# Attention with 64-row tiles of two heads apart, or with zero-padded block-diagonal operands of 128 rows

## The chip, the cores and the metric

The kernel runs on one core of one Trainium2 chip. The metric is the device time of one execution in microseconds (us); the kernel before has a median of 2174.85 us over 3 runs. All tensors are float32 in memory. Engines are called by the profile's names: PE (TensorE matmul), PEld (its weight loads), DVE (VectorE), ACT (ScalarE), POOL (GpSimd), SP (SyncE). L720 is line 720 of the kernel before.

## What is computed

Four conditioned layers on x, brought to 64 sequences of T = 64 tokens with 256 features: a transformer block with 16 heads of 64, one with 16 heads of 16 and SwiGLU, one with 16 heads of 16, GELU and a gated branch, and a low-rank layer. The change lies wholly in the attention of the first layer:

```python
# x: 64 sequences of 64 tokens, 256 features; HEADS, DH = 16, 64; INNER = 1024
qkv = x @ W_qkv
q, k, v = jnp.split(qkv, 3, axis=-1)
q = q.reshape(Bq, Tq, HEADS, DH)
k = k.reshape(Bq, Tq, HEADS, DH)
v = v.reshape(Bq, Tq, HEADS, DH)
attn = jnp.einsum('bqhd,bkhd->bhqk', q, k) * scale
attn = jax.nn.softmax(attn, axis=-1)
out = jnp.einsum('bhqk,bkhd->bqhd', attn, v).reshape(Bq, Tq, INNER)
return out @ W_out + b_out
```

## The kernel before

Tokens lie in the free dimension, features in the 128 partitions. The 4096 tokens are cut into 8 chunks of 512 (8 sequences each). The first layer's attention, `attention0`, handles per chunk 8 pairs of heads; one pair in one chunk is a step, so that there are 64 steps. Chunks 0 to 5 are three rounds of a hardware loop over two chunks; the order of work within a step is written by hand on each engine, and the engines meet at semaphores. A step's number within its chunk is j. The body of a chunk runs j = 2 to 7 and then j = 0 and 1 of the next chunk, the "tail".

PE in a step, in this order:

1. the S block (L720), scores of this step's pair: for each of 8 sequences and each of 2 heads one product of 64x64x64, float32, which is 16 matmuls. A head's 64 features are one half of the partitions (`rows`), a sequence's 64 tokens one half of the output partitions, so that four matmuls stand in four quarters of the array;
2. four transposes of the last step's softmax weights (L729) into bank TRA, then four transposes of the attention output of the step before that (L743) into bank TRB;
3. the projections of Q and K for the next pair (L439 to L441, twelve matmuls of 512 columns, with float32 split in a high and a low part) into banks BK[0] and BK[1];
4. the O block (L761), softmax weights by V, 16 matmuls of the same kind as the S block;
5. six matmuls with W_out (the "WO" matmuls, again L439 to L441, into tile O2);
6. in every second step the V block (L610): V for two pairs, 32 matmuls of 128 rows, 64 columns of weights and 128 moving columns, whose output lies alternately in the lower and the upper 64 partitions, into BK[0] and then BK[1];
7. in some steps a mean (L342, or L334 and L335) for the norm of a later chunk.

A float32 matmul is two records in the trace, a split one and a transpose are one record each.

S and O share the two banks of S2: head a = 0 is in bank 0, a = 1 in bank 1, and each bank holds S in its lower half and O in its upper half. So each block waits until DVE has read both what stood in its own half and what stands in the other: the S block waits for `s_sub` (the last S has been read) and `o_sb` (the last O), and the O block for `o_sb` and for `s_sub` of this step's S.

DVE in a step: the maximum of S (L897), S minus maximum (L900), the sum of the exponentials (L906), its reciprocal (L908), the low part OL of the transposed output (L911), which PE needs for the WO matmuls, and O times reciprocal (L919, tile Ot). After a V block it copies the second half of V (L637). At the ends of some steps stand parts of the norm of later chunks: at j = 2 L370 to L378, at j = 4 L360, at j = 5 L386, in the tail L365 and the residual L450.

ACT in a step: copies of the transposes (L818, L822), the exponential (L825), the copies of Q (L619) and K (L621) out of BK, and of the first half of V (L629). POOL has only parts of the norm, and the residual.

Of the kernel before, what the change touches and what calls it, by code (L numbers as in the profile page):

```python
# [7 lines left out]
ACT = mybir.ActivationFunctionType  # L8
# [5 lines left out]
P = 128  # L14
# [37 lines left out]
def cond_stack_kernel(nc, io):  # L52
    ctx = ExitStack()
    with ctx:
# [436 lines left out]
        def attention0(st, nxt):  # L491
            if True:
                fr, nf, wt = st.front, nxt.front, nxt.weights
                WQK, WO, WV = st.WQK, st.WO, st.WV
                TRA, TRB = BK[2], BK[3]
                S = S2[:, :, 0:TL * T].rearrange("p a (t k) -> p a t k", k=T)
                O = S2[:, :, TL * T:2 * TL * T].rearrange("p a (t d) -> p a t d", d=DH0)
# [5 lines left out]
                KT = [work.take(f"KT0_{i}", [P, CH]) for i in range(2)]  # L503
                VP = [work.take(f"VP0_{i}", [P, CB, 2, DH0]) for i in range(2)]
# [72 lines left out]
                def pe_proj(pe, G, jj, c, p, first):  # L577
# [21 lines left out]
                def pe_v(pe, G, jj, c, p):  # L599

                    for hf in range(2):
                        if hf == 0:
                            pe.wait_ge(q_sb.h, q_sb.at(G + 1))
                        else:
                            pe.wait_ge(ka_sb.h, ka_sb.at(G + 1))
# [9 lines left out]
                def act_proj(act, G, jj, c):  # L615
# [5 lines left out]
                    nc.scalar.activation(KT[jj % 2][:], BK[1][:], ACT.Copy).then_inc(ka_sb.h, 1)  # L621

                def act_v(act, jj, c):
                    if jj % 2 == 0:
                        gr = c * 4 + jj // 2
                        act.wait_ge(v_ps.h, v_ps.at(2 * gr + 1))
                        if not (isinstance(gr, int) and gr < 2):
                            act.wait_ge(o_ps.h, o_ps.at(2 * gr - 2))
                        nc.scalar.activation(VP[(jj // 2) % 2][:, 0:4], BK[0][:].rearrange("p (b r d) -> p b r d", b=4, r=2), ACT.Copy).then_inc(va_sb.h, 1)  # L629

                def dve_v(dve, jj, c):
                    if jj % 2 == 0:
                        gr = c * 4 + jj // 2
                        dve.wait_ge(v_ps.h, v_ps.at(2 * gr + 2))
                        if not (isinstance(gr, int) and gr < 2):
# [22 lines left out]
                with nc.Block() as block:  # L658
# [23 lines left out]
                    def _(pe):  # L682
# [1442 lines left out]
```

## Time and profile before

| | |
|---|---|
| median of 3 runs | 2174.85 us |
| the runs | 2174.85, 2163.29, 2175.49 us |
| the profiled execution: its time / its span | 2174.85 / 2173.0 us |
| granted clock of TensorE, mean | 0.959 |
| busy over the span: PE, PEld, DVE, ACT, POOL | 1923.1, 1488.1, 1320.1, 998.8, 817.1 us |
| S blocks (L720), first and last record start | 58.1 and 622.0 us |
| O blocks (L761), first and last record start | 73.6 and 628.6 us |

The span is the time from the first to the last instruction on the core; 1.85 us of the profiled execution's time lie outside it. Matmuls are pipelined, and the end of one in the trace is modelled: the next may start before it. So PE's costs are best read as distances from start to start.

### The profile page before, as it was taken

How to read it: one execution, taken by the hardware profiler on the slowest of the kernel's cores; microseconds unless marked ns; L12 is line 12 of the kernel's file. 1: busy time of each engine (PE TensorE's matmuls, PEld its weight loads, DVE VectorE, ACT ScalarE, POOL GpSimd, SP SyncE). 2: the span in 40 equal slices, each digit the busy share in tenths (PEclk: the TensorE clock that was granted, in tenths of full speed). 3: DMA queues.
4: the chain of work that ended last, by engine and by line, in shares of the span. 5: the costliest groups of instructions: out<-in, count | busy, mean ns of one | idle time of the engine just before them, and what ended most of it. 6: DMA issues, size and time to landing. Idle time of an engine off the chain costs nothing. (4 is left out here: it accounts for less than half of the span.)

```text
span 2173.0 us, 44682 instructions
## 1 busy us (share of the span) xinstructions
PE 1923.1 (89%) x17318; PEld 1488.1 (68%) x17318; DVE 1320.1 (61%) x2026; ACT 998.8 (46%) x1693; POOL 817.1 (38%) x733
## 2 busy tenths in 40 slices
PE   5999999999979997678887899969999889988897
PEld 3678777877867775466666677747676667776674
DVE  3454555455545554688878566757888745544554
ACT  2434433443346664456656333324555556653232
POOL 1210211021113434667777233456777633340000
PEclk7999999999999999899989999999999999999998
DMA  5100000000020000000000000010000000003222
GB/s 178 69 2 2 2 2 2 2 2 2 2 64 1 0 0 18 27 2 3 2 1 2 27 0 0 0 40 2 2 0 2 1 30 0 0 1 117 76 68 78
DMA packets 25884, 44.97 MB, mean 21 GB/s; under 512 B 3952, under 2 KB 11952, under 8 KB 25584
## 3 DMA queue, kind: packets, MB, share of 16 engines
q1 hardware_dynamic: 25712, 42.48, 5.9%
q8 instruction: 132, 2.16, 0.4%
q14 instruction: 40, 0.33, 0.0%
HBM read 36.18 MB, written 6.29 MB: 20 GB/s over the span
## 5 line engine op out<-in xcount | busy, mean ns | idle before, releaser
L1165 DVE TENSOR_TENSOR Glb<-Gfb,Ghb 128x512 fp32r<-128x512 f32 x176 | 164.3, 943 | 101.3 <-ACT Ghb L1116 99.6
L321 POOL TENSOR_TENSOR Tm<-Dv,MOD 128x512 f32<-128x512 f32 x96 | 110.5, 1171 | 248.7 <-DVE Dv L378 159.9
L439 PE MATMUL bank<-HH,W1b 128*128 128x512 f32 x448 | 185.0, 413 | 13.6 <-PEq L1445 7.3
L439 PE MATMUL O<-Ghb,W2b 128*128 128x512 f32 x352 | 144.1, 409 | 49.5 <-DVE Glb L1165 47.8
L440 PE MATMUL bank<-HL,W1b 128*128 128x512 f32 x448 | 178.0, 397 | 0.0
L441 PE MATMUL bank<-HH,W1b 128*128 128x512 f32 x448 | 177.9, 397 | 0.0
L459 POOL TENSOR_TENSOR spare<-RT 128x1 f32<-128x1 f32 x32 | 6.5, 202 | 414.9 <-DVE RT L450 414.9
L310 POOL TENSOR_TENSOR XS<-Tm 128x512 f32<-128x512 f32 x48 | 68.0, 1416 | 221.2 <-ACT Tm L276 221.1
L441 PE MATMUL O<-Ghb,W2b 128*128 128x512 f32 x352 | 138.6, 394 | 0.0
L440 PE MATMUL O<-Glb,W2b 128*128 128x512 f32 x352 | 138.3, 393 | 0.0
L1596 ACT ACTIVATE PTa<-bank 128x512 f32<-128x512 f32 x128 | 69.8, 594 | 126.2 <-PE bank L1476 126.1
L439 PEld LDWEIGHTS O<-Ghb,W2b 128*128 128x128 f32 x352 | 66.3, 188 | 83.1 <-DVE Glb L1165 64.9
L610 PEld LDWEIGHTS bank<-WV,H 128*64 128x64 f32 x2048 | 111.5, 137 | 11.7 <-issue 11.6
L610 PE MATMUL bank<-WV,H 128*64 128x128 f32 x2048 | 119.2, 275 | 0.0
L1115 ACT ACTIVATE Gfb<-bank,bias_cols 128x512 f32<-128x512 f32 x128 | 87.8, 686 | 60.9 <-PE bank L441 55.7
L637 DVE COPY VP<-bank 128x512 f32<-128x512 f32 x32 | 22.1, 692 | 148.1 <-PE bank L610 148.1
L439 PEld LDWEIGHTS bank<-HH,W1b 128*128 128x128 f32 x448 | 86.8, 194 | 36.1 <-issue 18.0
L439 PE MATMUL bank<-HH,WQK 128*128 128x512 f32 x256 | 106.8, 417 | 4.2 <-DVE HL L386 4.2
L1322 PE MATMUL bank<-WQKa,HH 128*128 128x512 f32 x256 | 91.2, 439 | 20.1 <-PEq L1043 9.2
L818 ACT ACTIVATE PT<-bank 128x512 f32<-128x512 f32 x64 | 38.3, 599 | 148.1 <-PE bank L729 147.9
L328 POOL TENSOR_TENSOR H<-Tm,MOD 128x512 f32<-128x512 f32 x96 | 100.5, 1068 | 11.9 <-POOL Tm L321 10.6
L440 PEld LDWEIGHTS bank<-HL,W1b 128*128 128x128 f32 x448 | 86.8, 194 | 21.5 <-issue 3.3
(255 smaller groups left out, 5215.0 us busy)
## 6 DMA issues: line engine op xcount, KB each, us to landing
w<-l_w_dram SPq DMA_DIRECT2D x33, 256.0 KB, 3.5
wm<-w_mods_dram SPq DMA_DIRECT2D x6, 768.0 KB, 6.1
X<-xT_dram SPq DMA_DIRECT2D x16, 256.0 KB, 6.7
out_dram<-XO SPq DMA_DIRECT2D x8, 512.0 KB, 2.7
W2b_f<-l_w_dram SPq DMA_DIRECT2D x11, 256.0 KB, 5.2
WQK_f<-l_wqk_dram SPq DMA_DIRECT2D x8, 256.0 KB, 8.8
W1b_0f<-l_w_dram SPq DMA_DIRECT2D x8, 256.0 KB, 3.6
WV<-l_wv_dram SPq DMA_DIRECT2D x1, 1024.0 KB, 10.5
```

Of the source, the lines that this page charges most:

```text
L310: nc.gpsimd.tensor_tensor(XS[:], Tm[:, 0], Tm[:, 1], ALU.add).then_inc(f_ss.h, 1)
L321: nc.gpsimd.tensor_tensor(Tm[:, k].rearrange("p (b t) -> p b t", t=T), Dv[:, k].rearrange("p (b t) -> p b t", t=T), m, ALU.mult).then_inc( ...
L328: last = nc.gpsimd.tensor_tensor(H32[p][:, k].rearrange("p (b t) -> p b t", t=T), Tm[:, k].rearrange("p (b t) -> p b t", t=T), m, ALU.add)
L439: nc.tensor.matmul(out, w_lo_ap, x_hi, start=first, stop=False)
L440: nc.tensor.matmul(out, w_hi_ap, x_lo, start=False, stop=False)
L441: return nc.tensor.matmul(out, w_hi_ap, x_hi, start=False, stop=last)
L610: last = nc.tensor.matmul(BK[hf][h2 * T:(h2 + 1) * T, b * P:(b + 1) * P], H32[p][:, k, bb * T:(bb + 1) * T], WV[:, k, h2, jj:jj + 2, :], s ...
L818: nc.scalar.activation(PT[(j + 1) % 2][:].rearrange("p t q -> p (t q)"), TRA[:], ACT.Copy).then_inc(pt_sb.h, 1)
L1115: nc.scalar.activation(Gf[m % 2][:], src, ACT.Gelu, bias=bias(0, m))
L1165: nc.vector.tensor_tensor(Gl[m % gb][:], gf, Gh[m % gb][:].bitcast(F32), ALU.subtract).then_inc(g_lo.h, 1)
L1322: last = nc.tensor.matmul(QKB[:], (HH, HL)[xp][p][:, k, t * P:(t + 1) * P], WQK[wp][:, k], start=(i == 0 and k == 0), stop=(i == 2 and k = ...
L1596: nc.scalar.activation(PT[:, 4 * i:4 * i + 4].rearrange("p r q -> p (r q)"), bank[:], ACT.Copy).then_inc(pt_sb.h, 1)
```

## The change

S and O get a bank of S2 each: S bank 0, O bank 1. K is stored as `KB`, for each sequence a block-diagonal operand: head 0 in partitions 0 to 63 and the first 64 columns, head 1 in partitions 64 to 127 and the last 64 columns, the rest zero. V is stored in the same way as `VB`. One matmul of 128 rows, 64 columns of weights and 128 moving columns then does both heads of a sequence, and a block has 8 matmuls where it had 16. The zeros are written once, by four memsets on POOL at the start of the stage. The waits on the other half of a bank go: `o_sb` and the increment of `s_go` ahead of the S block, `s_sub` and `s_go` ahead of the O block. ACT writes the lower partitions of KB and VB, DVE the upper ones, each with instructions of 64 partitions by 512 elements: DVE has a new copy in every step (`dve_proj`), and both engines have two copies after a V block where each had one. PE waits for the DVE copies too.

```diff
-                TRA, TRB = BK[2], BK[3]
-                S = S2[:, :, 0:TL * T].rearrange("p a (t k) -> p a t k", k=T)
-                O = S2[:, :, TL * T:2 * TL * T].rearrange("p a (t d) -> p a t d", d=DH0)
+                TRA, TRB, S, O = BK[2], BK[3], S2[:, 0, :], S2[:, 1, :]
...
-                KT = [work.take(f"KT0_{i}", [P, CH]) for i in range(2)]
-                VP = [work.take(f"VP0_{i}", [P, CB, 2, DH0]) for i in range(2)]
+                KB = [work.take(f"KB0_{i}", [P, CB, 2, T]) for i in range(2)]
+                VB = [work.take(f"VB0_{i}", [P, CB, 2, 2, DH0]) for i in range(2)]
...
                     if not first:
                         if jj % 2:
-                            pe.wait_ge(va_sb.h, va_sb.at(gr + 1))
+                            pe.wait_ge(va_sb.h, va_sb.at(2 * gr + 1)); pe.wait_ge(vd_sb.h, vd_sb.at(2 * gr + 1))
...
                             if jj % 2:
-                                pe.wait_ge(vd_sb.h, vd_sb.at(gr + 1))
+                                pe.wait_ge(va_sb.h, va_sb.at(2 * gr + 2)); pe.wait_ge(vd_sb.h, vd_sb.at(2 * gr + 2))
                             else:
-                                pe.wait_ge(ka_sb.h, ka_sb.at(G))
+                                pe.wait_ge(ka_sb.h, ka_sb.at(G)); pe.wait_ge(kd_sb.h, kd_sb.at(G))
...
-                    nc.scalar.activation(KT[jj % 2][:], BK[1][:], ACT.Copy).then_inc(ka_sb.h, 1)
+                    nc.scalar.activation(KB[jj % 2][0:T, :, 0, :], BK[1][0:T, :].rearrange("p (b t) -> p b t", t=T), ACT.Copy).then_inc(ka_sb.h, 1)
...
+                def dve_proj(dve, G, jj, c):
+                    dve.wait_ge(k_ps.h, k_ps.at(G + 1))
+                    if not (isinstance(G, int) and G < 2):
+                        dve.wait_ge(s_ready.h, s_ready.at(G - 1))
+                    nc.vector.tensor_copy(KB[jj % 2][T:P, :, 1, :], BK[1][T:P, :].rearrange("p (b t) -> p b t", t=T)).then_inc(kd_sb.h, 1)
 
                 def dve_v(dve, jj, c):
                     if jj % 2 == 0:
                         gr = c * 4 + jj // 2
-                        dve.wait_ge(v_ps.h, v_ps.at(2 * gr + 2))
-                        if not (isinstance(gr, int) and gr < 2):
-                            dve.wait_ge(o_ps.h, o_ps.at(2 * gr - 2))
-                        nc.vector.tensor_copy(VP[(jj // 2) % 2][:, 4:8], BK[1][:].rearrange("p (b r d) -> p b r d", b=4, r=2)).then_inc(vd_sb.h, 1)
+                        for hf in range(2):
+                            dve.wait_ge(v_ps.h, v_ps.at(2 * gr + hf + 1))
+                            if not (isinstance(gr, int) and gr < 2):
+                                dve.wait_ge(o_ps.h, o_ps.at(2 * gr - 2))
+                            nc.vector.tensor_copy(VB[(jj // 2) % 2][T:P, 4 * hf:4 * hf + 4, :, 1, :],
+                                                  BK[hf][T:P, :].rearrange("p (b r d) -> p b r d", b=4, r=2)).then_inc(vd_sb.h, 1)
...
-                                pe.wait_ge(q_sb.h, q_sb.at(g + 1)); pe.wait_ge(ka_sb.h, ka_sb.at(g + 1))
+                                pe.wait_ge(q_sb.h, q_sb.at(g + 1)); pe.wait_ge(ka_sb.h, ka_sb.at(g + 1)); pe.wait_ge(kd_sb.h, kd_sb.at(g + 1))
                                 pe.wait_ge(s_sub.h, s_sub.at(g))
-                                pe.wait_ge(o_sb.h, o_sb.at(g - 1))
-                                pe.sem_inc(s_go.h, 1)
                                 for t in range(TL):
                                     for b in range(2):
                                         bb = 2 * t + b
-                                        for a in range(2):
-                                            rows = slice(a * T, (a + 1) * T)
-                                            last = nc.tensor.matmul(S[b * T:(b + 1) * T, a, t], Q[j % 2][rows, bb * T:(bb + 1) * T],
-                                                                    KT[j % 2][rows, bb * T:(bb + 1) * T], start=True, stop=True)
+                                        last = nc.tensor.matmul(S[b * T:(b + 1) * T, t * P:(t + 1) * P], Q[j % 2][:, bb * T:(bb + 1) * T],
+                                                                KB[j % 2][:, bb].rearrange("p a t -> p (a t)"), start=True, stop=True)
                                 last.then_inc(s_ready.h, 1)
...
                                 pe.wait_ge(o_sb.h, o_sb.at(g - 1))
-                                if more or not tail:
-                                    pe.wait_ge(s_sub.h, s_sub.at(g + 1))
-                                pe.sem_inc(s_go.h, 1)
...
                             if ahead:
                                 cn, jn, pn = nxt(c, j, p)
+                                dve_proj(dve, g + 1, jn, cn)
                             if weights:
                                 dve.wait_ge(o_ps.h, o_ps.at(g))
...
                     def _(pool):
+                        for i in range(2):
+                            nc.gpsimd.memset(KB[i][:], 0.0).then_inc(step_p.h, 1)
+                            nc.gpsimd.memset(VB[i][:], 0.0).then_inc(step_p.h, 1)
                         fr.pool_ss(pool, 0)
```

The O block changes as the S block does (`VB` for `VP`), `act_v` as `dve_v`, and DVE's L897, L900 and L919 read the same 512 elements from one bank. Everything else, the later layers too, is as before.

On PE, in a step of the loop without a V block, this stands from the S block to the transposes, before:

```order
L711 REGISTER_ALU
L720 MATMUL S<-KT_1_258,Q_1_256 64x64 [waits o_sb,s_sub,q_sb,ka_sb]
L720 MATMUL S<-KT_1_258,Q_1_256 64x64 x15
L729 MATMUL bank<-ident,SP_0_261 128x128 [waits pt_sb,p_exp]
L729 MATMUL bank<-ident,SP_0_261 128x128 x3
```

and now, with KB the padded K:

```order
L719 REGISTER_ALU
L724 MATMUL S<-KB_1_258,Q_1_256 64x128 [waits kd_sb,s_sub,ka_sb,q_sb]
L724 MATMUL S<-KB_1_258,Q_1_256 64x128 x7
L733 MATMUL bank<-ident,SP_0_261 128x128 [waits pt_sb,p_exp]
L733 MATMUL bank<-ident,SP_0_261 128x128 x3
```

Sixteen matmuls have become eight of twice the rows and twice the columns; the wait for `o_sb` went and one for `kd_sb`, DVE's copy of K, came.

On DVE, in the steps j = 2 and 3 of the loop's first chunk, this stands from OL of the one to Ot of the other, before:

```order
L911 TENSOR_TENSOR OL_267<-bank,OH_266 128x512 [waits ot_hi]
L919 TENSOR_TENSOR Ot_265<-S,rs_270 128x512 [waits ot_ps,p_rec,o_ps]
L369 REGISTER_ALU
L370 SCALAR_TENSOR_TENSOR V_183<-V_182 128x512 [waits f_rs]
L372 TENSOR_TENSOR V_183<-V_183,V_181 128x512 [waits f_n1]
L374 SCALAR_TENSOR_TENSOR V_183<-V_183,V_182 128x512 [waits f_n2]
L378 TENSOR_TENSOR Dv<-Dv,V_183 128x1024 [waits f_n3]
```

and now, with the copy to KB between them:

```order
L913 TENSOR_TENSOR OL_267<-bank,OH_266 128x512 [waits ot_hi]
L632 REGISTER_ALU
L635 COPY KB_1_258<-bank 64x8x64 [waits s_ready,k_ps]
L922 TENSOR_TENSOR Ot_265<-S,rs_270 128x512 [waits ot_ps,p_rec,o_ps]
L369 REGISTER_ALU
L370 SCALAR_TENSOR_TENSOR V_183<-V_182 128x512 [waits f_rs]
L372 TENSOR_TENSOR V_183<-V_183,V_181 128x512 [waits f_n1]
L374 SCALAR_TENSOR_TENSOR V_183<-V_183,V_182 128x512 [waits f_n2]
L378 TENSOR_TENSOR Dv<-Dv,V_183 128x1024 [waits f_n3]
```

The new copy stands behind OL, which PE's WO matmuls wait for, and ahead of Ot and of the norm's four instructions.

## Rows read from the trace of the kernel before

**Rows 1.** Busy time of each engine in one stretch of the stage.
```profile
core 0: us, PE busy (x) PEld busy (x) DVE busy (x) ACT busy (x) POOL busy (x), PEclk, DMA share, GB/s
200.00:300.00 100.00, 96.45 (x1354) 78.14 (x1350) 51.51 (x85) 39.65 (x69) 15.43 (x13) 0.98 0.01 2
```

**Rows 2.** Groups of PE's instructions by line, 100 to 780 us: busy, mean ns.
```profile
L610 PE MATMUL bank<-WV,H 128*64 128x128 f32 x1856 | 107.7, 274 | 0.0
...
L761 PE MATMUL S<-VP,PT 64*64 64x64 f32 x1952 | 42.4, 224 | 2.5 <-DVE SP L900 1.7 <-ACT PT L818 0.3 <-issue 0.2
```

**Rows 3.** Timeline of PE over one step: start us, us, engine, line, records.
```profile
322.99 0.69 PE L761 MATMUL S<-VP,PT 64*64 64x64 f32 x32
323.62 0.50 PE L439 MATMUL O<-OH,WO 128*128 128x512 f32 x1
...
325.21 3.71 PE L610 MATMUL bank<-WV,H 128*64 128x128 f32 x64
328.85 0.69 PE L720 MATMUL S<-KT,Q 64*64 64x64 f32 x32
329.48 0.66 PE L729 MATMUL bank<-ident,SP 128*128 128x128 f32 x4
329.97 0.60 PE L743 MATMUL bank<-ident,Ot 128*128 128x128 f32 x4
```

**Rows 4.** Timeline of PE, 328.7 to 329.0 us, records under way, and another V block.
```profile
328.43 0.49 PE L610 MATMUL bank<-WV,H 128*64 128x128 f32 x5
...
359.18 3.71 PE L610 MATMUL bank<-WV,H 128*64 128x128 f32 x64
362.82 0.50 PE L334 MATMUL bank<-FB,mean_w 128*128 128x512 f32 x1
```

**Rows 5.** Timeline of PE and DVE at j = 3 of a chunk, from the norm on.
```profile
372.60 0.69 DVE L370 SCALAR_TENSOR_TENSOR V<-V 128x512 f32<-128x512 f32 x1 [0.47 <-ACT V L290]
372.89 0.69 PE L720 MATMUL S<-KT,Q 64*64 64x64 f32 x32
...
375.92 0.68 DVE L897 TENSOR_REDUCE mx<-S 128x8 f32<-128x512 f32 x1
...
377.58 0.69 PE L761 MATMUL S<-VP,PT 64*64 64x64 f32 x32 [0.21 <-DVE SP L900]
...
378.07 0.64 DVE L911 TENSOR_TENSOR OL<-bank,OH 128x512 fp32r<-128x512 f32 x1
...
378.85 0.47 PE L439 MATMUL O<-OH,WO 128*128 128x512 f32 x1 [0.58 <-DVE OL L911]
```

**Rows 6.** Timeline of PE and DVE at j = 5 and at j = 6 of that chunk.
```profile
391.38 1.22 DVE L360 TENSOR_TENSOR Dv<-X,bank 128x1024 f32<-128x1024 f32 x1 [1.46 <-PE bank L335]
391.77 0.66 PE L729 MATMUL bank<-ident,SP 128*128 128x128 f32 x4
...
392.65 0.66 PE L743 MATMUL bank<-ident,Ot 128*128 128x128 f32 x4 [0.23 <-DVE Dv L360]
...
406.26 0.69 PE L761 MATMUL S<-VP,PT 64*64 64x64 f32 x32
406.36 0.64 DVE L911 TENSOR_TENSOR OL<-bank,OH 128x512 fp32r<-128x512 f32 x1
...
407.15 0.47 PE L439 MATMUL O<-OH,WO 128*128 128x512 f32 x1 [0.19 <-DVE OL L911]
```

**Rows 7.** Groups of DVE's and ACT's instructions by line, 100 to 780 us.
```profile
L911 DVE TENSOR_TENSOR OL<-bank,OH 128x512 fp32r<-128x512 f32 x62 | 39.8, 642 | 2.1 <-ACT OH L822 2.1
L637 DVE COPY VP<-bank 128x512 f32<-128x512 f32 x29 | 20.1, 692 | 136.3 <-PE bank L610 136.3
...
L621 ACT ACTIVATE KT<-bank 128x512 f32<-128x512 f32 x59 | 35.1, 595 | 29.9 <-PE bank L441 29.9
L629 ACT ACTIVATE VP<-bank 128x512 f32<-128x512 f32 x29 | 17.3, 597 | 103.7 <-PE bank L610 103.7
```

**Rows 8.** Timeline of the stage's start on DVE and POOL.
```profile
8.23 0.17 DVE L858 MEMSET mean_f<- 128x128 f32 x1
...
22.07 1.26 POOL L310 TENSOR_TENSOR XS<-Tm 128x512 f32<-128x512 f32 x1 [21.61 <-ACT Tm L276]
```

More of the change, by code:

```diff
@@ L604, in pe_v @@
                         else:
-                            pe.wait_ge(ka_sb.h, ka_sb.at(G + 1))
+                            pe.wait_ge(ka_sb.h, ka_sb.at(G + 1)); pe.wait_ge(kd_sb.h, kd_sb.at(G + 1))
                         for b in range(CB // 2):
@@ L633, in dve_v @@
                         gr = c * 4 + jj // 2
-                        dve.wait_ge(v_ps.h, v_ps.at(2 * gr + 2))
-                        if not (isinstance(gr, int) and gr < 2):
-                            dve.wait_ge(o_ps.h, o_ps.at(2 * gr - 2))
-                        nc.vector.tensor_copy(VP[(jj // 2) % 2][:, 4:8], BK[1][:].rearrange("p (b r d) -> p b r d", b=4, r=2)).then_inc(vd_sb.h, 1)
+                        for hf in range(2):
+                            dve.wait_ge(v_ps.h, v_ps.at(2 * gr + hf + 1))
+                            if not (isinstance(gr, int) and gr < 2):
+                                dve.wait_ge(o_ps.h, o_ps.at(2 * gr - 2))
+                            nc.vector.tensor_copy(VB[(jj // 2) % 2][T:P, 4 * hf:4 * hf + 4, :, 1, :],
+                                                  BK[hf][T:P, :].rearrange("p (b r d) -> p b r d", b=4, r=2)).then_inc(vd_sb.h, 1)
                 M_NORM, M_HH, M_HL = 2, 4, 5
@@ L749, in step @@
                                 jw = (j - 1) % PAIRS
-                                groups = c * 4 + (jw // 2 + 1 if j else 0)
+                                gr2 = g + 1 - jw % 2
                                 pe.wait_ge(pt_sb.h, pt_sb.at(g))
-                                pe.wait_ge(va_sb.h, va_sb.at(groups)); pe.wait_ge(vd_sb.h, vd_sb.at(groups))
+                                pe.wait_ge(va_sb.h, va_sb.at(gr2)); pe.wait_ge(vd_sb.h, vd_sb.at(gr2))
                                 pe.wait_ge(o_sb.h, o_sb.at(g - 1))
-                                if more or not tail:
-                                    pe.wait_ge(s_sub.h, s_sub.at(g + 1))
-                                pe.sem_inc(s_go.h, 1)
                                 for t in range(TL):
                                     for b in range(2):
-                                        for a in range(2):
-                                            rows = slice(a * T, (a + 1) * T)
-                                            last = nc.tensor.matmul(O[b * T:(b + 1) * T, a, t], PT[jw % 2][rows, t, b * T:(b + 1) * T],
-                                                                    VP[(jw // 2) % 2][rows, 2 * t + b, jw % 2], start=True, stop=True)
+                                        last = nc.tensor.matmul(O[b * T:(b + 1) * T, t * P:(t + 1) * P], PT[jw % 2][:, t, b * T:(b + 1) * T],
+                                                                VB[(jw // 2) % 2][:, 2 * t + b, jw % 2].rearrange("p a d -> p (a d)"), start=True, stop=True)
                                 last.then_inc(o_ps.h, 1)
@@ L809, in _ @@
                         st.weights.high(act, 4)
+                        act.wait_ge(step_p.h, step_p.at(4))
                         act_proj(act, 0, 0, 0)
@@ L889, in _ @@
                         st.weights.low(dve, 4)
+                        dve.wait_ge(step_p.h, step_p.at(4))
+                        dve_proj(dve, 0, 0, 0)
                         dve_v(dve, 0, 0)
@@ L976, in _ @@
                         chunks(pool, body)
-                d_in.passed(16 * n_small); step_v.passed(step_v.pending)
+                d_in.passed(16 * n_small); step_p.passed(4); step_v.passed(step_v.pending)
                 n = NCH * PAIRS
-                for c in (q_ps, k_ps, q_sb, ka_sb, s_ready, s_max, s_sub, p_exp, p_sum, p_rec, pt_ps, pt_sb, o_ps, o_sb,
-                          ot_ps, ot_hi, ot_lo, out_ready, v_ps):
+                for c in (q_ps, k_ps, q_sb, ka_sb, kd_sb, s_ready, s_max, s_sub, p_exp, p_sum, p_rec, pt_ps, pt_sb, o_ps, o_sb,
+                          ot_ps, ot_hi, ot_lo, out_ready, v_ps, va_sb, vd_sb):
                     c.passed(n)
-                va_sb.passed(n // 2); vd_sb.passed(n // 2)
                 out_taken.passed(2 * NCH); x_added.passed(NCH)
```

20 lines of the change are left out of this document (10 added, 10 removed).

## The prediction

> **What bounds the kernel now.** I read the page's table of busy time, then the windows by 100 us, to see which engine sets the pace of the stage that is changed. There PE is busy 96 of 100 us and DVE 52, at a granted clock of 0.98, which is practically the full 2.4 GHz [rows 1]. So PE is the bound, and what counts is what PE's own instructions cost plus the few gaps in which it waits for DVE. The groups by line come next: all S and O blocks together are small beside the V blocks, although they have as many records [rows 2]. Then the timeline of one step: PE's price for a block is the distance from its first start to the first start of what follows, since ends are modelled. Last come the places where that distance is longer than elsewhere: these are the waits that the change could remove.
>
> **Term 1, the S and O blocks.** An O block takes 323.62 − 322.99 = 0.63 us for its 32 records, and an S block 329.48 − 328.85 = 0.63 us [rows 3]. The new block has 8 float32 matmuls, 16 records, of 128 rows, 64 weight columns and 128 moving columns, with the output alternately in the lower and the upper partitions. That is exactly the form of the V block, so its row is the price. 64 records take 328.85 − 325.21 = 3.64 us [rows 3]. To part the fixed share from the share of a record: 59 of the 64 had started before the one at 328.43 [rows 4], so one takes (328.43 − 325.21)/59 = 54.6 ns, and 3.64 − 64 × 0.0546 = 0.15 us is fixed, the price of going into the block and out of it. A V block that is followed by a matmul of the full array (362.82 − 359.18 = 3.64) pays the same [rows 4]. So a new block costs 16 × 0.0546 + 0.15 = 1.02 us, 0.39 us more than now. In words: before, four 64x64x64 products filled four quarters of the array at once; now half of what the array multiplies is zeros. There are 64 S and 64 O blocks: 128 × 0.39 = **+49.9 us**. All of it is on the path, as PE does these blocks between its other work with nothing beside them.
>
> The price of the new form has bounds on both sides. Below: if the fixed 0.15 us were not paid by these blocks at all, each would cost 0.87, and the term would be 30.7. Above: if the two halves of the output did not overlap, a record would cost about what a transpose of 128 columns does, (329.97 − 329.48)/4 = 0.12 us [rows 3], and the block 16 × 0.12 + 0.15 = 2.07. I take 1.02, since its row has the very same shape.
>
> **Term 2, V block to S block.** Now 128x64 tiles are followed by 64x64 tiles; after the change by tiles of the same form. Then I expect no exit and no entry between them, so the fixed 0.15 us is paid once less where S follows V at once: V for j = 4, 6 and 0, about 23 times in 64 steps. 23 × 0.15 = **−3.4 us**; bounds are 0 and −3.4. The Trainium skill, page "TensorEngine Tiling (Array Packing)", section "Tiling Modes", says that a change of mode drains TensorE while a change of tile within a mode doesn't; by that rule these 23 switches fall away and those around the other blocks stay, and the same −3.4 us comes out.
>
> **Term 3, waits of PE on DVE.** In each of the 8 chunks four distances are longer than their usual value:
> - j = 3: the norm (from 372.60) holds up the maximum L897 to 375.92, 3.03 us after the S block's start at 372.89 [rows 5]. The O block waits for S to be read, as it shares its banks: idle before it 0.21 in the row, from start to start about 0.29 more than at other O blocks. That wait is removed by the change. Then the WO matmuls wait for OL: 378.85 − 377.58 = 1.27 us, 0.64 more than the 0.63 of a block [rows 5].
> - j = 5: the transposes of Ot wait for L360, which reads the bank that they write: 392.65 − 391.77 = 0.88 against 0.49 [rows 3, 6]: 0.39.
> - j = 6: WO waits for OL again: 407.15 − 406.26 = 0.89 [rows 6]: 0.26.
>
> Together 1.58 us in a chunk, 12.7 in 8. What is late next? I shift the rows by what term 1 does. At j = 3 the norm starts by ACT's results, which follow the K projection of the step before; its S block is 0.39 later, but PE's next S block is 0.78 later, since an O block stands between. So L897 starts 3.03 − 0.39 = 2.64 us after the S block's start, and OL ends at (378.07 + 0.64 − 372.89) − 0.39 = 5.43. The O block starts at 377.58 − 0.29 − 372.89 + 0.39 = 4.79 and WO would start at 4.79 + 1.02 = 5.81: OL is in time by some 0.4 us. At j = 5 L360 ends 392.60 − 391.77 = 0.83 after L729's start; the new S block moves L729 and what follows 0.39 later against it, so the excess of 0.39 is covered. At j = 6 OL ends 0.74 us after the O block's start, and now the WO matmuls start 1.02 + 0.39 after that same point. So **−12.7 us**, because PE has got slower, not because DVE got faster; the bounds are 0 and −12.7.
>
> **Term 4, what is added on DVE and ACT.** The copy to KB is 512 elements out of PSUM, like OL (0.642) and the V copy (0.692) [rows 7]; half the partitions does not make it shorter in my count. So DVE gets 0.69 in each step and 0.69 more in every second: 1.04 us a step. Its load is 0.515 × 8.95 (63 steps between the first and the last S block, 622.0 − 58.1) = 4.6 us a step; it becomes 5.65 of 9.5, 60%. ACT gets one more copy of 0.60 in every second step [rows 7] beside 40 of 100 us. So neither becomes the bound on average, and what matters is place. The KB copy stands behind OL, so that WO does not wait for it. Ot behind it waits for the O block anyway, which ends about 1 us after the K bank is full: 0.69 fits. S of the next step needs KB 2.5 us after the K bank is full (O block 1.02 and WO 1.54), and the copy needs 0.8. The second V copies on both engines run while PE does the next S block and transposes, and the projection that reuses the bank comes behind these. The load is 0 us on the path; the cover is thinnest at j = 3, by the 0.4 us above.
>
> **Term 5, the memsets.** POOL does nothing until 22.07 us, the blocks start near 8 us [rows 8]. 6144 elements per partition cost 8.2 us at DVE's memset (0.17 for 128) and 15.1 us at POOL's own rate for an addition (1.26 for 512) [rows 8]. By the first they hide wholly, by the second they end 1 us late. I take 0, for POOL has only to write; bounds 0 and +1.1.
>
> **Sum.** 49.9 − 3.4 − 12.7 = +33.8 us. The profiled execution took 2174.85 us (span 2173.0 and 1.85 outside), which is also the median, so the forecast is **2208.7 us**, +1.6%.
>
> **Rivals.**
> - *A: the block is bound by its number of instructions.* Then 16 records for 32 make good what the doubled columns cost, the block stays at 0.63 us, and terms 2 and 3 remain: 2174.85 − 16.1 = 2158.7, not slower. For it: starts in an S block are 0.63/32 = 20 ns apart, close enough to suspect the issue. Against it: the V block has the new form and takes 57 ns per record, fixed share included. It decides from where a new block costs less than 0.63 + 16.1/128 = 0.76 us, 38 ns a record. The Trainium skill, page "TensorE: Matmul & The Clock Gate", section "Back-to-back issue gap", counts some 60 cycles for any matmul up to 64 columns and 134 for 128; by that a block of half as many matmuls would grow only by 16 × 134/(32 × 60) = 1.12, to 0.70 us, and an estimate with it is 2167.7. The trace does not bear this out, with 20 ns per record of 64 columns in place of 25.
> - *B: DVE comes late.* If its copies, which read a bank together with ACT, push OL behind the end of O where DVE's work is bunched, the 12.7 us stay and the 0.69 of a copy is added at three places of each chunk (j = 3, 5, 6), 16.6 us: 2208.7 + 12.7 + 16.6 = 2238.0. For it: the bunch of rows 5 is real. Against it: each cover worked out above is positive.
> - *C: no overlap of the two output halves.* 128 × (2.07 − 0.63) = 184 − 16.1: 2343. Against it: the V row; for it only that the two matmuls now have different weights and data, while in V both use one sequence.
>
> **How the numbers follow.** Forecast 0.84, A 0.06, B 0.08, C 0.02. A measurement of this kernel can tell about 1% from no change, 21.7 us, as its three runs lie within 0.6%. The forecast's own bounds are 2190 (term 1 without the fixed share at 128 blocks) and 2222 (term 3 not recovered, memsets late); with some room for the runs' spread and a part of B the range is 2186 to 2227. Slower by over 1% (above 2196.6) holds nine tenths of the forecast's 0.84, B and C: 0.86. Within 1%: the rest of the forecast and most of A, 0.12. Faster by over 1%: 0.02.
>
> **What would show it.** Right: new S and O blocks at about 1.02 us from start to start, 0.87 where S follows V; the idle of WO behind OL and of the O block gone; DVE near 60% and PE above 96% busy in the stage; nothing changed behind 660 us but a shift. Wrong: a block near 0.63 (A) or 2 us (C), waits of PE for L635 or L644 (the DVE copies) or a longer one for OL (B), or a step of the granted clock in the stage, which is in none of these sums.

## The result, and the profile after

The changed kernel takes 2204.07 us (median of 4 runs, 2197.68 to 2216.82) beside 2171.54 us of the kernel before: ratio 1.0165, 95% interval 1.0138 to 1.0191. It is slower by 1.65%; forecast were 1.6% and 2208.7 us. The profiled execution took 2202.69 us, span 2200.9.

The windows view of the same 100 us as in [rows 1]:

```profile
200.00:300.00 100.00, 96.88 (x932) 78.33 (x930) 57.62 (x92) 39.10 (x68) 11.90 (x10) 1.00 0.01 2
```

PE is as full as before, with a third fewer instructions: what it does takes longer. The granted clock was 0.98 in this window before and is 1.00 now. DVE went from 51.5 to 57.6; over the whole of 100 to 600 us it went from 263.3 to 302.0 us of 500, which is from 52.7% to 60.4%. The timeline of PE from a V block on, which answers to [rows 3] (L724 is the S block now, L760 the O block, L608 the V block):

```profile
319.33 3.71 PE L608 MATMUL bank<-WV,H 128*64 128x128 f32 x64
322.87 1.04 PE L724 MATMUL S<-KB,Q 128*64 128x128 f32 x16
323.85 0.66 PE L733 MATMUL bank<-ident,SP 128*128 128x128 f32 x4
```

The V block now lasts 322.87 − 319.33 = 3.54 us to the next start, where it was 3.64, and the S block behind it 323.85 − 322.87 = 0.98, where the usual one is 1.02: 0.14 us together, which is what the prediction called the fixed share of 0.15. The timeline of PE and DVE at j = 3, which answers to [rows 5]:

```profile
311.90 1.09 PE L724 MATMUL S<-KB,Q 128*64 128x128 f32 x16
...
314.53 0.69 DVE L899 TENSOR_REDUCE mx<-S 128x8 f32<-128x512 f32 x1
...
316.69 0.64 DVE L913 TENSOR_TENSOR OL<-bank,OH 128x512 fp32r<-128x512 f32 x1
316.72 1.09 PE L760 MATMUL S<-VB,PT 128*64 128x128 f32 x16
317.36 0.69 DVE L635 COPY KB<-bank 64x512 f32<-64x512 f32 x1
317.75 0.50 PE L439 MATMUL O<-OH,WO 128*128 128x512 f32 x1
```

The maximum starts 2.63 us behind the S block, OL ends 5.43 us behind it, and WO starts at 5.85 without an idle note: it no longer waits. PE's waits for DVE's stream of steps in the kernel before, from its waits view of 100 to 780 us (engine, line, waited for, us in total, times, longest; the longest for OL and for SP, 2.5 and 0.9 us, lie behind the last S block):

```profile
PE O L439 <- DVE OL L911: 8.6, 16, 2.5
PE bank L743 <- DVE Dv L360: 1.8, 8, 0.2
PE S L761 <- DVE SP L900: 1.7, 5, 0.9
```

and all waits of PE in the changed kernel, 60 to 650 us:

```profile
PE S L724 <- issue: 4.4, 2, 2.4
PE bank L747 <- issue: 2.2, 2, 1.1
PE O L533 <- DVE MOD L558: 1.5, 1, 1.5
```

No wait for DVE's stream of steps is left; there are only the loop's two turns and one wait in the preamble. The new copies (groups by line of DVE) and the memsets (timeline of POOL):

```profile
L635 DVE COPY KB<-bank 64x512 f32<-64x512 f32 x59 | 41.0, 695 | 37.8 <-PE bank L441 37.2
L644 DVE COPY VB<-bank 64x512 f32<-64x512 f32 x58 | 40.3, 695 | 109.8 <-PE bank L608 109.8
...
8.00 0.95 POOL L957 MEMSET KB<- 128x1024 f32 x1 [7.54 <-POOLq L124]
...
11.61 1.80 POOL L958 MEMSET VB<- 128x2048 f32 x1
21.83 1.26 POOL L310 TENSOR_TENSOR XS<-Tm 128x512 f32<-128x512 f32 x1 [8.42 <-ACT Tm L276]
```

The memsets end at 13.4 us, 8 us before POOL is first wanted. Where the time came from: the stretch from the first to the last S record (view of one line) was 58.1 to 622.1 us, 564.0, and is now:

```profile
L724 PE MATMUL S<-KB,Q x1024: 272/273/324, 56.6 to 654.7; 128*64 128x128 f32 x171
```

598.1 us, 34.1 more. The span grew by only 27.9 us: the stage began 1.5 us earlier, and what follows it was 4.7 us shorter in this execution. The medians differ by 32.5. The stretch leaves out what follows the stage, so it is the better ruler for the change, and I use it below. It still holds the falls of the granted clock within the stage, and these are not the same in the two profiles. The kernel before has two, behind an idle time of PE of 1.95 us and behind the first turn of the loop:

```profile
63.00:68.00 5.00, 3.45 (x9) 1.22 (x10) 1.40 (x6) 1.48 (x3) 0.00 (x0) 0.66 1.03 381
218.00:228.00 10.00, 7.67 (x100) 6.19 (x96) 5.48 (x9) 2.73 (x5) 3.73 (x3) 0.83 0.01 3
...
221.71 1.13 PE L720 MATMUL S<-KT,Q 64*64 64x64 f32 x32 [2.33 <-issue]
```

The changed kernel's clock is 1.00 in every window of its stretch. In the first of the two places L535, eight records, takes 3.30 us to the next start; its counterpart L533 takes 1.73 in the changed kernel. In the second the S block takes 1.06 us in place of 0.63, the transposes 0.91 and 0.71 in place of 0.49 and 0.36, and the first projection matmul 0.46 in place of 0.31. Together that is some 2.9 us of lower clock in the 564.0. So the change costs this stage about 37 us at an equal clock, and not 34.1.

One run of the kernel of experiment 11 took 3168.71 us at a granted clock of 0.56, where its other three took 2238.68 to 2242.41 us; it is left out of that kernel's figures.

### The profile page after: what moved, and what is told of

It is laid out like the page before. It is cut to its first block and busy times, and to the rows that moved or that the text cites. A ratio compares the mean times of both kernels' runs of the same rounds, so it can differ in the third digit from the quotient of the medians.

```text
span 2200.9 us, 40916 instructions
## 1 busy us (share of the span) xinstructions
PE 1962.6 (89%) x15270; PEld 1524.0 (69%) x15270; DVE 1387.8 (63%) x2122; ACT 1016.6 (46%) x1725; POOL 825.0 (37%) x737
## 5 line engine op out<-in xcount | busy, mean ns | idle before, releaser
L439 PE MATMUL bank<-HH,W1b 128*128 128x512 f32 x448 | 185.6, 414 | 13.4 <-PEq L1449 7.1
L310 POOL TENSOR_TENSOR XS<-Tm 128x512 f32<-128x512 f32 x48 | 69.9, 1456 | 220.5 <-ACT Tm L276 220.5
L608 PEld LDWEIGHTS bank<-WV,H 128*64 128x64 f32 x2048 | 111.2, 137 | 11.4 <-issue 11.4
L608 PE MATMUL bank<-WV,H 128*64 128x128 f32 x2048 | 118.8, 274 | 0.0
L644 DVE COPY VB<-bank 64x512 f32<-64x512 f32 x64 | 44.5, 695 | 117.7 <-PE bank L608 117.7
L628 ACT ACTIVATE VB<-bank 64x512 f32<-64x512 f32 x64 | 37.8, 591 | 157.0 <-PE bank L608 157.0
```

The costliest lines, as they stand in the source:

```text
L310: nc.gpsimd.tensor_tensor(XS[:], Tm[:, 0], Tm[:, 1], ALU.add).then_inc(f_ss.h, 1)
L439: nc.tensor.matmul(out, w_lo_ap, x_hi, start=first, stop=False)
L608: last = nc.tensor.matmul(BK[hf][h2 * T:(h2 + 1) * T, b * P:(b + 1) * P], H32[p][:, k, bb * T:(bb + 1) * T], WV[:, k, h2, jj:jj + 2, :], s ...
L644: nc.vector.tensor_copy(VB[(jj // 2) % 2][T:P, 4 * hf:4 * hf + 4, :, 1, :], BK[hf][T:P, :].rearrange("p (b r d) -> p b r d", b=4, r=2)).th ...
```

## The experiments

Each was compared with the kernel before, run beside it on the same chip. "Stretch" is the distance from the first to the last S record. By the windows of each profile, the falls of the clock took from it at most 3.4 us in the kernel before, nothing in the changed kernel and in experiments 3 and 5, 5.2 us in experiments 1 and 9, 3.4 in 2 and 12, 1.7 in 4 and 1.8 in 10 (each is the sum of length times one minus granted clock).

**1. The old waits put back** into the changed kernel:

```diff
                                 pe.wait_ge(s_sub.h, s_sub.at(g))
+                                pe.wait_ge(o_sb.h, o_sb.at(g - 1))
+                                pe.sem_inc(s_go.h, 1)
...
+                                if more or not tail:
+                                    pe.wait_ge(s_sub.h, s_sub.at(g + 1))
+                                pe.sem_inc(s_go.h, 1)
```

> The changed kernel with the old waits put back: o_sb and s_go ahead of the S block, this step's s_sub and s_go ahead of the O block. Nothing else differs. My theory: the waits of PE on DVE went because PE's blocks got 0.39 us longer, not because the waits were dropped; at j = 3 the subtraction now ends about 0.7 us before the O block is due, so the waits put back are met when PE comes to them. Time of the changed kernel within 0.1% (2204 us, ratio to the kernel before 1.0165 +- 0.002), and in the trace O blocks 0.318 us behind the last projection matmul everywhere. Rival (dropping the waits is what paid): the O block at j = 3 waits again, 0.29 us in each of 8 chunks, +2.3 us, and up to +12.7 us if the WO waits come back with it.

Measured: 2209.63 us, ratio 1.0172 (1.0141 to 1.0203). The ratio is as expected, the time itself 5.6 us above the changed kernel's and outside my 0.1%. The interval holds both the 1.0165 of my theory and the rival's small figure, not its large one. The stretch is 603.0 us (56.2 to 659.2), 4.9 longer, but its two falls of the clock cover that, and V, S and O blocks have the distances of the changed kernel. The trace decides. The O block at a j = 3 starts 0.31 us behind the last projection matmul, as everywhere, and the waits view has only the turns of the loop and the preamble's wait again:

```profile
321.18 0.39 PE L441 MATMUL bank<-HH,WQK 128*128 128x512 f32 x1
321.49 1.09 PE L765 MATMUL S<-VB,PT 128*64 128x128 f32 x16
...
PE S L726 <- issue: 4.8, 2, 2.6
PE bank L735 <- issue: 2.0, 2, 1.2
PE O L533 <- DVE MOD L558: 1.7, 1, 1.7
```

So the waits that the change drops are worth nothing in the changed kernel; they are met anyway.

**2 and 3. The norm's bunch made short**, in the kernel before and in the changed one:

```diff
-                nc.vector.tensor_tensor(V3[:], V3[:], V1[:], ALU.mult).then_inc(f_n2.h, 1)
+                nc.vector.tensor_tensor(V3[:, 0:w], V3[:, 0:w], V1[:, 0:w], ALU.mult).then_inc(f_n2.h, 1)
...
-                                    f.dve_norm(dve, cc)
+                                    f.dve_norm(dve, cc, 8)
```

> The kernel before, with the three norm instructions L370, L372 and L374 of the attention's steps cut from 512 to 8 columns (so the norm of later chunks is computed for 8 columns only; their order, semaphores and places stay). DVE's bunch at j = 2 is 1.8 us shorter. My theory: both waits of PE at j = 3 (O block 0.29 us, WO behind OL 0.64 us) vanish in all 8 chunks: -7.4 us, ratio 0.9966 to the kernel before, while the waits at j = 5 (0.39) and j = 6 (0.26) stay. Rival (these distances are PE's own and have nothing to do with DVE): no difference.

> The changed kernel, with the same three norm instructions cut to 8 columns in the attention's steps. My theory: there is no wait left at j = 3 for it to remove, so the time is that of the changed kernel within 0.1% (ratio to the kernel before 1.0165 +- 0.002). Together with the run before_light_norm: the step from old to new form costs 33.8 + 7.4 = 41 us without the bunch, 33.8 with it. Rival (DVE still holds PE up after the change, and the gain of term 3 did not come): another -4 to -7 us here too.

Both kernels leave out most of the norm: three of its instructions do 8 of 512 columns. Their results are wrong, and only their times are of use.

Measured: before 2164.55 us, ratio 0.9959 (0.9938 to 0.9979), stretch 557.6 (57.0 to 614.6) beside 564.0. Changed 2205.44 us, ratio 1.0148 (1.0116 to 1.0180), stretch 598.5 beside 598.1. The same cut on DVE takes 6.4 us from the old stage, for 7.4 expected, and nothing from the new one. In each pair the clock took the same from both stretches. PE's waits in the old kernel with the short bunch, 70 to 620 us:

```profile
PE bank L743 <- DVE Dv L360: 1.8, 8, 0.2
PE O L439 <- DVE OL L911: 1.7, 7, 0.6
PE S L761 <- DVE SP L900: 0.7, 1, 0.7
```

What was at j = 3 is gone, what was at j = 5 and 6 has stayed; the waits of 0.6 and 0.7 us lie behind the last S block. With run 1 this shows term 3 for j = 3: a slower PE covers what DVE is late with. For j = 5 and 6 no run takes the cause away; there it rests on the waits view of the changed kernel, where they are gone.

**4. The same columns in twice the instructions**:

```diff
-                                        last = nc.tensor.matmul(S[b * T:(b + 1) * T, t * P:(t + 1) * P], Q[j % 2][:, bb * T:(bb + 1) * T],
-                                                                KB[j % 2][:, bb].rearrange("p a t -> p (a t)"), start=True, stop=True)
+                                        for a in range(2):
+                                            last = nc.tensor.matmul(S[b * T:(b + 1) * T, t * P + a * T:t * P + (a + 1) * T], Q[j % 2][:, bb * T:(bb + 1) * T],
+                                                                    KB[j % 2][:, bb, a], start=True, stop=True)
```

> The changed kernel with each matmul of an S or O block issued as two of 64 moving columns (16 matmuls, 32 records in a block, all of 128 rows): the same array work, zeros included, in twice the instructions. My theory (a block costs what its columns cost): 32 x 27.3 ns + 0.15 = 1.02 us a block, the time of the changed kernel within 0.3%, 2204 us. Rival A (a block is bound by its number of instructions): 32 records at 54.6 ns, 1.9 us a block, +112 us, 2316 us; or, if a record of 64 columns with its weight load has a floor between the two, the trace shows it as the record's distance, each 5 ns above 27.3 adding 20 us.

Measured: 2217.03 us, ratio 1.0202 (1.0162 to 1.0241). Blocks in its timeline:

```profile
316.32 1.20 PE L725 MATMUL S<-KB,Q 128*64 128x64 f32 x32
317.45 0.65 PE L734 MATMUL bank<-ident,SP 128*128 128x128 f32 x4
```

A block lasts 1.13 us, not 1.02 and not 1.9. With 0.15 fixed that is 30.6 ns for a record of 64 columns where 27.3 was half of a record of 128. The 3.3 ns more, on each of 32 records in 128 blocks, are 13.5 us, and the medians differ by 13.0. (The stretch, 608.5 us, is only 10.4 longer; the idle 2.2 us ahead of L747 behind the turns are not there.) So twice the instructions for the same columns make a block 11% longer, and rival A falls; my "within 0.3%" was too narrow (0.6%). The run also gives the plainest comparison with the old block: both have 32 records of 64 columns, but the old one has tiles of 64 rows, four at work together, and takes 0.63 us, and this one has 128 rows and takes 1.13.

**5. The copy ahead of OL** in the changed kernel: `dve_proj` moved up in DVE's step.

```diff
+                            if (not tail and (more or j < PAIRS - 1)) or (tail and more):
+                                cn, jn, pn = nxt(c, j, p)
+                                dve_proj(dve, g + 1, jn, cn)
                             if not first:
                                 dve.wait_ge(ot_hi.h, ot_hi.at(g - 1))
...
-                                dve_proj(dve, g + 1, jn, cn)
```

> The changed kernel with DVE's copy to KB moved from behind OL to ahead of it; DVE's load stays the same. My theory (the copy is free only by its place): the copy can start 0.13 us behind the O block's start, OL then ends 1.5 us behind it, and the WO matmuls, due 1.02 us behind it, wait 0.6 us in each of 62 steps: +37 us, 2241 us. Rival (DVE has idle time enough and the place does not matter): no difference to the changed kernel, 2204 us.

Measured: 2244.36 us, ratio 1.0335 (1.0316 to 1.0355), 40 us above the changed kernel where 37 were expected. In one step of it:

```profile
325.15 1.09 PE L760 MATMUL S<-VB,PT 128*64 128x128 f32 x16
325.26 0.69 DVE L635 COPY KB<-bank 64x512 f32<-64x512 f32 x1 [0.57 <-PE bank L441]
325.99 0.69 DVE L916 TENSOR_TENSOR OL<-bank,OH 128x512 fp32r<-128x512 f32 x1
...
326.93 0.49 PE L439 MATMUL O<-OH,WO 128*128 128x512 f32 x1 [0.68 <-DVE OL L916]
```

WO starts 1.78 us behind the O block, in place of 1.03, and the waits view of the stretch has 59 such waits, 34.6 us together. The same 0.69 us of work that is free behind OL costs about its full length in nearly every step ahead of it. Rival B named a real mechanism; it is the place in the queue that kept it out.

**6 to 8. More work on DVE in the kernel before**, where PE has not got slower, at the copy's place: an addition of two tiles in SBUF, the same cut to 8 columns, and a maximum over one tile.

```diff
+                def dve_load(dve, G):
+                    dve.wait_ge(k_ps.h, k_ps.at(G + 1))
+                    nc.vector.tensor_tensor(KX[T:P], ZX[T:P], ZX[T:P], ALU.add)
...
+                                dve_load(dve, g + 1)
```

> The kernel before with one more DVE instruction of 64 partitions by 512 elements (about 0.69 us) in each step, at the place where the changed kernel has its copy to KB (behind OL, ahead of Ot, started by the full K bank), between tiles that nothing else uses. PE, ACT and all other waits are as before. My theory (the load has no price at this place, even where PE has not got slower): within 0.1% of the kernel before. Rival B (DVE's bunches turn added load into waits of PE): the waits at j = 3 and 6 grow by up to 0.69 us each, +11 us, ratio 1.005.

> The kernel before_dve_load with its added instruction cut from 512 to 8 elements: the same instructions, next to no work. before_dve_load was 0.3% slower in time, but the changed stage in its profile was as long as before (577.6 against 577.2 us). Theory 'load' (DVE's added work costs 6.7 us somewhere): ratio 1.000. Theory 'program' (added instructions and semaphores as such, through where the loop's code lies or the clock after the loop's turns, make it): ratio 1.003 again.

> The kernel before_dve_load with its added addition of two tiles in SBUF replaced by a maximum over one tile of the same 64 x 512 elements (about 0.68 us on DVE, one input). In before_dve_load the addition took 1.67 us in place of 0.69 where POOL was at work, and held up Ot and then the S block. Theory 'POOL' (the 0.3% of before_dve_load comes from two-input work beside POOL, which the copies out of PSUM of the changed kernel don't have): each added instruction takes 0.7 us everywhere, no S block waits 0.8 us for Ot, ratio below 1.002. Theory 'load' (0.69 us of DVE work a step costs 0.3% by itself): ratio 1.003 again.

Measured: the addition 2177.21 us, ratio 1.0031 (1.0018 to 1.0043); cut to 8 columns 1.0006 (0.9989 to 1.0023); the maximum 1.0009 (0.9993 to 1.0025). My first expectation missed: a small price was there. It seems to be no price of DVE time as such, as the maximum is just as long (682 ns) and costs nothing that can be told; but the intervals of the two overlap, so the times alone don't settle it. The timeline of the addition, where POOL was at work:

```profile
297.42 1.29 POOL L300 TENSOR_TENSOR XS<-X 128x512 f32 x1
297.58 1.67 DVE L634 TENSOR_TENSOR KX<-ZX 64x512 f32<-64x512 f32 x1
...
299.27 0.69 DVE L926 TENSOR_TENSOR Ot<-S,rs 128x512 f32<-128x512 f32 x1
300.21 0.69 PE L725 MATMUL S<-KT,Q 64*64 64x64 f32 x32 [0.77 <-DVE Ot L926]
```

It took 1.67 us, Ot came late and the S block, which shares its banks with O, waited 0.77 us. Two such waits are in the profile, 1.5 us; the other 5 us of the 6.8 between the medians I could not find in the stage and leave open (the profiled execution took 2172.77 us, 4.4 less than the median). The addition of 8 columns at the same place of its own run:

```profile
297.67 1.29 POOL L300 TENSOR_TENSOR XS<-X 128x512 f32 x1
297.83 1.16 DVE L634 TENSOR_TENSOR KX<-ZX 64x8 f32<-64x8 f32 x1
```

Its median is 0.16 us. So 1.0 us came on top of a short addition as of a long one: what is added is a wait and not slower work. The maximum never took more than 686 ns. The copies of the changed kernel read PSUM and take 695 ns on average. The Trainium skill, page "SBUF — State Buffer", section "Who interferes with whom", says that a DVE instruction with two SBUF inputs contends with a GpSimd instruction that reads SBUF, and one with at most one SBUF input, outside the modes that use two ports, does not. These three runs agree with it: 1.67 and 1.16 us beside POOL for the additions, and no longer time for the maximum.

**9 and 10. The waits taken out of the kernel before** by another order on DVE. The first version moved the norm behind j = 3 and L386 behind j = 6:

```diff
-                M_NORM, M_HH, M_HL = 2, 4, 5
+                M_NORM, M_HH, M_HL = 3, 4, 6
```

> The kernel before with two numbers of its table changed: the norm's instructions behind step j = 3 (not 2), L386 behind j = 6 (not 5), on DVE and, for the norm, on ACT. All work is done. My theory: the waits at j = 3 (0.29 + 0.64) and j = 6 (0.26) go in 8 chunks, that at j = 5 (0.39) stays: -9.5 us, ratio 0.9956. This would be the fastest version. Rival: the moved instructions meet another wait (the norm's end reaches POOL 7 us later, which could hold up the copy HH at j = 4), and the time stays or grows.

Measured: 2192.62 us, ratio 1.0108 (1.0085 to 1.0131), slower. The norm stood behind the copy of V, which waits for the V block's end:

```profile
319.06 1.22 DVE L378 TENSOR_TENSOR Dv<-Dv,V 128x1024 f32<-128x1024 f32 x1
...
321.86 0.69 PE L761 MATMUL S<-VP,PT 64*64 64x64 f32 x32 [1.31 <-DVE SP L900]
...
324.85 1.27 POOL L304 TENSOR_TENSOR FB<-XS,FA 128x512 fp32r<-128x512 f32 x1
326.17 0.50 PE L334 MATMUL bank<-FB,mean_w 128*128 128x512 f32 x1 [1.39 <-POOL FB L304]
```

The bunch had only been moved by one step, and DVE's idle time, in front of that copy, stayed unused. That is half of the loss of 19.5 us in the stretch (583.5 us, 57.3 to 640.8). The other half is the rival of my expectation at another place: the norm's end reaches POOL later, POOL does L304 right behind its own part of the norm, and the mean L334 waits for it. In the stretch PE waited 8 times for SP, 10.3 us together, where it was 1.1 before, and 6 times for FB, 8.5 us together, where it was nothing; the clock took up to 1.8 us more. The second version keeps ACT's part at j = 2 (`M_NORM, M_HH, M_HL = 2, 4, 6`) and puts DVE's ahead of the copy:

```diff
+                                if j == M_NORM + 1:
+                                    f.dve_norm(dve, cc)
                             if ahead:
                                 dve_v(dve, jn, cn)
                             if not tail and not first:
```

> The kernel before with the norm's instructions on DVE one step later (j = 3) and AHEAD of the copy of V, where DVE sits idle while PE does the V block; L386 behind j = 6; ACT as before. All work is done. In before_spread the norm stood behind the copy of V, which waits for the V block's end, so that it held up the next step's maximum. My theory: the waits at j = 3 (0.93 us) and j = 6 (0.26 us) go in 8 chunks and no new one comes, as DVE is free from 379.3 to 384.3 us in the rows of the kernel before: -9.5 us, ratio 0.9956. Rival (the norm, 7 us later at POOL, holds up the mean of j = 4 or HH): no gain, ratio 1.000 or more.

Measured: 2161.93 us, ratio 0.9960 (0.9948 to 0.9972), stretch 554.5 (57.5 to 612.0), 9.5 us shorter. Of this the clock gave up to 1.6 us. In that stretch PE waits neither for SP nor for OL nor for FB. It is the fastest version, faster than both kernels, and does all the work.

```profile
372.79 0.68 DVE L370 SCALAR_TENSOR_TENSOR V<-V 128x512 f32<-128x512 f32 x1
...
373.64 3.71 PE L610 MATMUL bank<-WV,H 128*64 128x128 f32 x64
...
374.96 1.23 DVE L378 TENSOR_TENSOR Dv<-Dv,V 128x1024 f32<-128x1024 f32 x1
...
377.48 0.69 DVE L637 COPY VP<-bank 128x512 f32<-128x512 f32 x1 [1.30 <-PE bank L610]
```

The norm now lies wholly beside the V block, and DVE still idles 1.30 us before the copy.

**11 and 12. Fewer changes of form**: the changed kernel with the WO block moved ahead of the O block, which leaves O, V and S side by side, with the norm placed as in run 9 and then as in run 10.

```diff
+                            if not first:
+                                jo = (j - 2) % PAIRS
...
+                                last.then_inc(out_ready.h, 1)
                             if weights:
                                 jw = (j - 1) % PAIRS
```

> The changed kernel with the six WO matmuls ahead of the O block, so that O and the next S (in half of the steps O, V and S) follow each other in the same form of tiles, and with the spread norm of before_spread, so that OL is there in time. My theory (a change of form has a fixed price of 0.15 us, and only then): one of them less in each of 63 steps, -9.4 us against the changed kernel, 2195 us, ratio 1.012. Rival (the 0.15 us belongs to each block, whatever stands beside it): no difference, 2204 us.

> The changed kernel with the WO matmuls ahead of the O block, as in after_wo_first, and with the norm placed as in before_spread2. My theory: the 3.7 us wait of WO at j = 4 that after_wo_first had comes from the norm's place and goes, the gain of 0.15 us at 63 changes of form stays: 9.4 us below the changed kernel, less up to 7 us where OL is now due 1 us earlier (j = 4) and 3 us at j = 2: between 2195 and 2204 us, ratio 1.011 to 1.015. Rival (WO ahead of O is late by itself, whatever the norm does): well above 2204 us.

Measured: 2239.19 us, ratio 1.0313 (1.0289 to 1.0337), with the norm at its bad place: in the stage PE waits 29.4 us for OL, 3.6 at the longest, and the mean granted clock is 0.96. Then 2201.42 us, 1.0132 (1.0109 to 1.0155), stretch 588.6 (56.0 to 644.6) beside 598.1. The intervals of this and of the changed kernel overlap, but the stretch is 9.5 us shorter, and the timeline shows why:

```profile
342.99 0.39 PE L439 MATMUL O<-OH,WO 128*128 128x512 f32 x1
343.21 0.39 PE L440 MATMUL O<-OL,WO 128*128 128x512 f32 x1
...
344.44 1.09 PE L769 MATMUL S<-VB,PT 128*64 128x128 f32 x16
345.36 1.04 PE L724 MATMUL S<-KB,Q 128*64 128x128 f32 x16
346.34 0.66 PE L733 MATMUL bank<-ident,SP 128*128 128x128 f32 x4
```

O takes 0.92 and S 0.98 us where each took 1.02. The fixed 0.15 us belongs to the change of form, not to the block. And it is less than half of the price, as the full-array matmuls beside a block pay too. The first WO matmul is 0.22 us from the next here, behind a projection; in the changed kernel, behind an O block, it is 0.34 (310.66 − 310.32). The last projection matmul ahead of it is 0.23 us from the next here and 0.32 there, ahead of an O block. A step is so 0.3 to 0.35 us shorter, which would be some 20 us in 61 steps (an estimate from these distances). That the stretch is only 9.5 us shorter, as my 9.4 had it, is a coincidence: OL is late again in 11 steps, which makes the WO blocks start 4.7 us later in sum, and the clock took up to 3.4 us. The rest is spread over the steps, and I leave it open. Even so the padded form stays 1.3% behind the old one.

## Why the prediction was right

- **Bound.** PE, as read: busy 96.9 of 100 us after the change.
- **Term 1**, the blocks. The price taken from the V block, 1.02 us, came out at 1.02 to 1.03. Run 4 shows that columns set it.
- **Term 2**, V to S: 3.54 and 0.98 us in place of 3.64 and 1.02, 0.14 us at each of 23 places; run 12 shows the same in O and S. The lower bound of the forecast took these 3.4 us off as well as the fixed share that they come from, and so stands 3.4 us too low.
- **Term 3**, the waits. The predicted start of the maximum (2.64 us behind S) and end of OL (5.43) were 2.63 and 5.43. By the distances in the timeline of the whole stretch, the waits of the kernel before come to some 12 us (7.0 ahead of WO, 2.0 ahead of O, about 3 ahead of the transposes of Ot), where one chunk times 8 gave 12.7. Run 3 shows that nothing is left to gain at j = 3, run 1 that the dropped semaphores are not the reason.
- **Term 4**, the copies: 0.695 us each for 0.69. DVE stands at 60.4% from 100 to 600 us, for the 60 that I worked out; the window of [rows 1], with 57.6, is the lowest of the five of 100 us. That the place behind OL is what makes the KB copy free is shown by run 5. No run moved the V copies: that they cost nothing rests on the waits view.
- **Term 5**, the memsets. Both sizes were too long: they take 5.4 us (8.0 to 13.4), less than the 8.2 from DVE's short memset and the 15.1 from POOL's addition. The term of 0 stood.
- **What no term held.** At the loop's two turns PE idles 4.4 + 2.2 = 6.6 us, where the same view of the kernel before has `PE S L720 <- issue: 5.1, 2, 2.7`. That is 1.5 us more, of a kind that I had not looked at, and its cause stays open. The sum by the measured sizes, 128 × 0.40 − 3.4 − 12.7 + 1.5 = 36.6, is 2.5 us above the 34.1 of the stretch. The lower clock of some 2.9 us in the stretch of the kernel before makes up for it. The prediction had named a step of the clock as in none of its sums.

The mechanism is as forecast, and the sum is closer to the stretch (33.8 beside 34.1) than its parts allow. That is luck: 1.5 us at the loop's turns and 2.9 us of clock are in no term and have opposite signs, and at an equal clock the stage pays about 37. The same holds for 32.5 in the medians, which have an interval of about 30 to 41 us.

## What to carry to other kernels

Four small matmuls that fill the four quarters of the array together are full use of it. To join them with zeros halves the instructions and doubles the columns; price the new form by a row of the same shape elsewhere in the trace, and not by its number of instructions. When the bound engine gets slower, first look which waits this covers, since they are paid back without any semaphore being touched. And before merging anything, look for idle time in front of a copy that waits: moving the bunch there gave 0.4%, and one place further behind it cost 1.1%, half of it through another engine that the moved work reached later. Last, before two stretches are compared to a few us, set their granted clocks beside them.

## What the runs showed of the hardware

- A change of the form of tiles on PE (64x64, 128x64, full array) is paid on both sides of it. From the full array to 128x64 the last distance before was 0.32 us in place of 0.23, and the block behind it about 0.05 us longer; from 128x64 back to the full array the block was 0.10 us longer (O 1.02 against 0.92, V 3.64 against 3.54) and the first distance behind it 0.34 in place of 0.23. Going into a block and out of it costs so 0.3 to 0.35 us.
- A DVE addition with two inputs in SBUF took 1.67 us in place of 0.69 while POOL ran, and one of 8 columns 1.16 us in place of 0.16. L386, of the same kind, took 1.61 us beside POOL's L310 in the kernel before and 1.23 us in the changed one, where L310 starts 0.89 us behind it.
- The turn of the loop can cost more than its 2 to 3 us of idle time: in run 1 the granted clock was 0.52 from 232 to 239 us, right behind a turn, and 1.00 in the 7 us after. A full-array matmul of 512 columns stood 0.43 us from the next where 0.23 is usual, the lower of TensorE's two levels. PE had idled 2.6 us at that turn, done an S block at the full clock (1.02 us), and idled 1.2 us more among the transposes behind it. In the kernel before, PE idled 2.3 us at the first turn and the clock was 0.83 from 218 to 228 us; the changed kernel's own profile has the same turns without a fall (2.0 and 1.1 us idle at the first). Such falls can be one part of why runs of one kernel differ by 10 us and more.

```profile
232.00:239.00 7.00, 5.79 (x18) 4.58 (x17) 2.59 (x5) 2.31 (x4) 1.90 (x2) 0.52 0.01 2
```
